# Experts: scattering rows in groups of eight sequences into a region per expert, and the first layer computed transposed

### Which function is being tuned?

```python
def _L0_ffn_ref(x, W1, b1, W2, b2, Wr, br):
    ...
    logits = x @ Wr + br                    # (32, 100, 8)
    idx = jnp.argmax(logits, axis=-1)
    probs = jax.nn.softmax(logits, axis=-1)
    gates = jnp.take_along_axis(probs, idx[..., None], axis=-1)[..., 0]
    ...
    for ei in range(e):                     # 8 experts
        h = jax.nn.gelu(xf @ W1[ei] + b1[ei], approximate=False)   # 128 -> 512
        y = h @ W2[ei] + b2[ei]                                    # 512 -> 128
        mask = (idxf == ei).astype(xf.dtype)
        out = out + y * (gf * mask)[:, None]
    return out.reshape(b, s, d)

x = x + _L0_xattn_ref(_layernorm(x, axis=-1), ...)
x = x + _L0_ffn_ref(_layernorm(x, axis=-1), L0_ffn_W1, L0_ffn_b1, L0_ffn_W2, L0_ffn_b2, L0_ffn_Wr, L0_ffn_br)
x = x + _L1_attn_ref(_layernorm(x, axis=-1), ...)
```

### What does the change do?

- Each expert gets a region of 3328 rows in `routed` (`REGION`), so a token's row is the region's start plus its rank in the expert, and needs no total. Routing goes in four groups of eight sequences (`normalise`, `choose`, `rank`), and a group's eight scatters may be issued when its rows are known.
- Instead of filling all of `routed` ahead, 128 spare rows are stored behind each expert's last token once the counts are known, and 7 tiles of spare rows at the end of the tensor.
- Sync loads one tile at a time, at a row that it reads from `tile_row`.
- The first product has the weights as the stationary operand, in four pieces, and gives the hidden tile transposed. GELU adds the bias, now one value per partition, and writes it to SBUF from PSUM. The four transposes, their copy and VectorE's bias addition are gone; VectorE copies the tile's expert's weights and bias (128 x 516) into one of four buffers. ScalarE copies the transposed input instead of VectorE.
- The bias of the first layer is loaded by eight DMAs of 512 single elements, instead of one broadcast of 2 MB.

In the diff a long run of removed lines is cut to its first line, since these lines stand above.

```diff
+REGION = NB * S + 128
...
     E, F, FQ = 8, 512, 4
...
     TILES = (NB * S + E * (TILE - 1)) // TILE
+    IDLE = TILES - MOST
     G = 4
+    GS = 8
+    WB = F + FQ
     with ExitStack() as ctx:
         sp = Space(nc, ctx, "ex")
         sb, sem = sp.sb, sp.sem
-        w1, w2 = sb("w1", [D, E * F]), sb("w2", [D, E, FQ, D])
-        b1row, b2row = sb("b1row", [TILE, E * F]), sb("b2row", [TILE, E * D])
+        w1, w2 = sb("w1", [D, E, WB]), sb("w2", [D, E, FQ, D])
+        b2row = sb("b2row", [TILE, E * D])
+        w1now = [sb(f"w1now{i}", [D, WB]) for i in range(4)]
...
-        tile_expert = sb("tile_expert", [1, TILES], I32)
...
+        tile_expert, tile_row = sb("tile_expert", [1, TILES], I32), sb("tile_row", [1, TILES], I32)
+        w_in, scattered, filled = sem("w_in"), sem("scattered"), sem("filled")
+        routed = nc.dram_tensor("routed", (E * REGION + IDLE * TILE, D + 1), F32, kind="Internal").ap()
+        answers = nc.dram_tensor("answers", (NB * S + (E + IDLE) * TILE, D), F32, kind="Internal").ap()
...
             @block.sync
...
-                sync.wait_ge(zero_set, 1)
-                sync.dma_start(routed.rearrange("(p r) d -> p (r d)", p=TILE),
-                               spare_rows[:, :, :].rearrange("p r d -> p (r d)")).then_inc(zeroed, 16)
+                sync.dma_start(region[:, :], ins["c_region"]).then_inc(r_in, 16)
                 for h in range(2):
                     half = slice(4 * h, 4 * h + 4)
-                    sync.dma_start(w1[:, :].rearrange("p (e f) -> p e f", e=E)[:, half, :],
-                                   ins["L0_ffn_W1"][half].rearrange("e d f -> d e f")).then_inc(w_in, 16)
+                    sync.dma_start(w1[:, half, 0:F], ins["L0_ffn_W1"][half].rearrange("e d f -> d e f")).then_inc(w_in, 16)
                     sync.dma_start(w2[:, half, :, :], ins["L0_ffn_W2"][half].rearrange("e (j p) o -> p e j o", p=D))\
                         .then_inc(w_in, 16)
-                for dst, name in ((b1row, "L0_ffn_b1"), (b2row, "L0_ffn_b2")):
-                    sync.dma_start(dst[:, :], ins[name].rearrange("(a e) f -> a (e f)", a=1)
-                                   .broadcast_to([TILE, dst.shape[1]])).then_inc(w_in, 16)
+                sync.dma_start(b2row[:, :], ins["L0_ffn_b2"].rearrange("(a e) f -> a (e f)", a=1)
+                               .broadcast_to([TILE, E * D])).then_inc(w_in, 16)
+                with nc.allow_non_contiguous_dma(reason="4096 single elements, once"):
+                    for e in range(E):
+                        sync.dma_start(w1[:, e, F:WB], ins["L0_ffn_b1"][e].rearrange("(f p) -> p f", p=D)).then_inc(w_in, 16)
+                sync.wait_ge(spare_set, 1)
+                sync.dma_start(routed[E * REGION:E * REGION + IDLE * TILE].rearrange("(j p) d -> p j d", p=TILE),
+                               spare_rows[:, E:E + IDLE, :]).then_inc(filled, 16)
+                sync.wait_ge(tails_ready, 1)
+                for e in range(E):
+                    at = sync.value_load(tail_row[0:1, e:e + 1], min_val=0, max_val=E * REGION - TILE)
+                    sync.dma_start(routed[bass.ds(at, TILE)], spare_rows[:, e, :]).then_inc(filled, 16)
             @block.tensor
             def _(pe):
-                pe.wait_ge(r_in, 112)
...
+                pe.wait_ge(r_in, 128)
+                def count(g):
+                    flat = pick[:, g * GS:(g + 1) * GS, :].rearrange("p n e -> p (n e)")
+                    pe.wait_ge(picked, g + 1)
+                    at_least(pe, counts_read, g - 1)
+                    pe.matmul(counts[g % 2][0:S, 0:GS * E], before[:, :], flat, start=True, stop=True)
+                    pe.matmul(counts[g % 2][0:S, GS * E:2 * GS * E], ones[:, :], flat, start=True, stop=True)\
+                        .then_inc(counted, 1)
+                for k in range(NB + 1):
+                    if k < NB:
+                        pe.wait_ge(ln_done, k + 1)
+                        at_least(pe, xT_read, k - 1)
+                        pe.transpose(turned[k % 2][:, 0:S], xn[:, k, 0:D], st.ident[0:S, 0:S]).then_inc(xT_ready, 1)
+                    n = k - 1
+                    if n >= 0:
+                        g, i = n // GS, n % GS
+                        pe.wait_ge(xT_read, n + 1)
+                        if i == 0:
+                            at_least(pe, lg_read, g - 1)
+                        pe.matmul(lg[g % 2][0:S, i * E:(i + 1) * E], xnTs[n % 2][:, :], wr[:, :], start=True, stop=True)\
+                            .then_inc(lg_ready, 1)
+                        if i == GS // 2 and g > 0:
+                            count(g - 1)
+                count(NB // GS - 1)
             @block.scalar
             def _(act):
                 act.wait_ge(moments, 1)
                 act.activation(std[:, :], var[:, :], ACT.Sqrt).then_inc(std_ready, 1)
...
+                for n in range(NB):
+                    act.wait_ge(xT_ready, n + 1)
+                    at_least(act, lg_ready, n - 1)
+                    act.activation(xnTs[n % 2][:, :], turned[n % 2][:, 0:S], ACT.Copy).then_inc(xT_read, 1)
+                act.wait_ge(picked, NB // GS)
+                act.activation(logits[:, :, :], logits[:, :, :], ACT.Exp).then_inc(exp_done, 1)
             @block.gpsimd
             def _(pool):
-                def step(t):
...
                 for n in range(NB):
+                    if n % GS == 0:
+                        pool.wait_ge(rows_ready, n // GS + 1)
                     pool.indirect_dma_start(routed, bass.IndirectOffsetOnAxis(ap=row[:, n:n + 1], axis=0),
                                             xn[:, n, :], None).then_inc(scattered, 16)
...
             def _(dve):
                 link = Chain(dve, chain)
                 dve.memset(ones[:, :], 1.0)
-                link(dve.memset(spare_rows[:, :, :], 0.0))
...
+                link(dve.memset(spare_rows[:, :, :], 0.0))
+                dve.memset(past[:, :, 0:1], 1.0)
+                dve.memset(past[:, :, E + 1:E + 2], 0.0)
                 dve.wait_ge(std_ready, 1)
                 link(dve.reciprocal(st.rstd[:, :], std[:, :]))
-                dve.wait_ge(r_in, 112)
-                dve.tensor_copy(spare_rows[:, :, D], spare[:, :]).then_inc(zero_set, 1)
+                dve.wait_ge(r_in, 128)
+                dve.tensor_copy(spare_rows[:, :, D], spare[:, :]).then_inc(spare_set, 1)
+                dve.tensor_copy(upto[:, 0, :], region[:, 0:E])
                 dve.tensor_copy(xn[:, :, D], token[:, :])
-                def step(t):
...
+                def normalise(g):
+                    for n in range(g * GS, (g + 1) * GS):
+                        dve.tensor_scalar(xn[:, n, 0:D], st.xs[:, n, :], st.mean[:, n:n + 1], st.rstd[:, n:n + 1],
+                                          ALU.subtract, ALU.mult).then_inc(ln_done, 1)
+                def choose(g):
+                    now = slice(g * GS, (g + 1) * GS)
+                    def over_experts(v):
+                        return v[:, now].rearrange("p (n a) -> p n a", a=1).broadcast_to([S, GS, E])
+                    def over_sequences(v):
+                        return v[:, :].rearrange("p (a e) -> p a e", a=1).broadcast_to([S, GS, E])
+                    dve.wait_ge(lg_ready, (g + 1) * GS)
+                    dve.tensor_tensor(logits[:, now, :], lg[g % 2][0:S, 0:GS * E].rearrange("p (n e) -> p n e", n=GS),
+                                      over_sequences(brow), ALU.add).then_inc(lg_read, 1)
+                    dve.wait_ge(lg_read, g + 1)
+                    link(dve.tensor_reduce(best[:, now], logits[:, now, :], AX.X, ALU.max))
+                    dve.tensor_tensor(logits[:, now, :], logits[:, now, :], over_experts(best), ALU.subtract)\
+                        .then_inc(shifted, 1)
+                    dve.wait_ge(shifted, g + 1)
+                    link(dve.tensor_scalar(pick[:, now, :], logits[:, now, :], 0.0, None, ALU.is_equal))
+                    link(dve.tensor_tensor(pick[:, now, :], pick[:, now, :], over_sequences(pref), ALU.mult))
+                    link(dve.tensor_reduce(best[:, now], pick[:, now, :], AX.X, ALU.max))
+                    dve.tensor_tensor(pick[:, now, :], pick[:, now, :], over_experts(best), ALU.is_equal)\
+                        .then_inc(picked, 1)
+                def rank(g):
+                    now = slice(g * GS, (g + 1) * GS)
+                    dve.wait_ge(counted, g + 1)
+                    for i in range(GS):
+                        n = g * GS + i
+                        link(dve.tensor_tensor(upto[:, n + 1, :], upto[:, n, :],
+                                               counts[g % 2][0:S, (GS + i) * E:(GS + i + 1) * E], ALU.add))
+                    dve.tensor_tensor(place[:, now, :], upto[:, now, :],
+                                      counts[g % 2][0:S, 0:GS * E].rearrange("p (n e) -> p n e", n=GS), ALU.add)\
+                        .then_inc(counts_read, 1)
+                    dve.wait_ge(counts_read, g + 1)
```

(114 more changed lines are left out.)

148 lines of the change are left out of this document (20 added, 128 removed).

### What did one profiled run look like?

One profiled execution on the slowest core, in us unless ns is written; L12 is line 12 of the kernel. 1 busy time (PEld: TensorE's weight loads), 2 busy tenths in 40 slices (PEclk: granted clock), 3 DMA queues, 4 the chain that ended last, 5 costly groups with the idle time before them and its releaser, 6 DMA issues. The chain is left out here.

```text
span 1692.9 us, 40732 instructions
## 1 busy us (share of the span) xinstructions
PE 1386.2 (82%) x13158; PEld 1029.3 (61%) x13159; DVE 971.1 (57%) x3134; ACT 661.6 (39%) x1754; POOL 392.9 (23%) x649
## 2 busy tenths in 40 slices
PE   0799994999999979997239749999959999998453
PEld 0466653788888868886216525555537777775222
DVE  4577773555555535656414455555546666665876
ACT  0233331655566536664114313333324444442053
POOL 1455540000000005553443312222200000000022
PEclk9999996999999979997559959999979999998555
DMA  2000001000000000003311100000022222220001
GB/s 59 1 2 0 0 1 42 15 13 14 20 12 13 2 8 8 7 7 102 131 41 51 61 18 2 0 0 0 1 78 71 88 80 77 87 88 1 14 0 39
DMA packets 38433, 53.16 MB, mean 31 GB/s; under 512 B 10952, under 2 KB 28596, under 8 KB 38060
## 3 DMA queue, kind: packets, MB, share of 16 engines
q1 hardware_dynamic: 32834, 45.51, 8.7%
q0 software_dynamic: 3456, 5.20, 1.0%
q10 hardware_dynamic: 2026, 1.02, 0.2%
HBM read 44.20 MB, written 7.50 MB: 31 GB/s over the span
## 5 line engine op out<-in xcount | busy, mean ns | idle before, releaser
L846 DVE CUSTOM_DVE_ANT_0 xa_probs<-xa_psum,xa_mask_add 100x420 f32<-100x420 f32 x128 | 76.2, 595 | 143.5 <-PE xa_psum L747 134.2
L500 POOL TENSOR_TENSOR a_split<-a_qk,all_headmask 128x400 f32<-128x400 f32 x128 | 107.5, 860 | 188.0 <-ACT a_qk L354 185.5
L771 PE MATMUL xa_psum<-xa_probsT,xa_rows 105*128 105x100 f32 x1024 | 135.2, 275 | 0.0
L771 PEld LDWEIGHTS xa_psum<-xa_probsT,xa_rows 105*128 105x128 f32 x1024 | 124.6, 192 | 0.0
L361 ACT ACTIVATE a_probsT<-a_psum 100x800 f32<-100x800 f32 x64 | 53.6, 837 | 167.8 <-PE a_psum L297 167.8
L747 PE MATMUL xa_psum<-xa_ctxT,xa_qT 128*100 128x420 f32 x256 | 112.9, 524 | 0.0
L1457 PE MATMUL cp_h_bank<-cp_probsT,cp_rows 128*128 128x100 f32 (+1 forms) x768 | 106.9, 278 | 0.0
L1488 ACT ACTIVATE cp_probs<-cp_sbank,cp_low 100x512 f32<-100x512 f32 (+1 forms) x96 | 62.9, 656 | 107.0 <-DVE cp_low L1567 107.0
L1438 PE MATMUL cp_sbank<-cp_ctxT,cp_qT 128*100 128x512 f32 (+1 forms) x192 | 97.1, 588 | 1.3 <-ACT cp_probs L1488 1.1
L1457 PEld LDWEIGHTS cp_h_bank<-cp_probsT,cp_rows 128*128 128x128 f32 (+1 forms) x768 | 95.6, 191 | 3.2
L817 ACT ACTIVATE xa_probsT<-xa_psum 105x400 f32<-105x400 f32 x128 | 64.3, 503 | 80.8 <-PE xa_psum L759 80.8
(11 more groups left out here) (402 smaller groups left out, 3458.0 us busy)
## 6 DMA issues: line engine op xcount, KB each, us to landing
cp_rows<-in_ctx SPq DMA_DIRECT2D x32, 704.0 KB
xa_rows<-in_ctx SPq DMA_DIRECT2D x16, 210.0 KB
routed<-er_spare_rows SPq DMA_DIRECT2D x1, 2064.0 KB, 7.5
ex_xin<-routed SPq DMA_DIRECT2D x8, 258.0 KB
ex_w<-in_L_ffn_W SPq DMA_DIRECT2D x2, 1024.0 KB
ex_b1row<-in_L_ffn_b SPq DMA_DIRECT2D x1, 2048.0 KB
ex_back<-answers SPq DMA_DIRECT2D x4, 400.0 KB
xb_rows<-in_ctx SPq DMA_DIRECT2D x16, 52.5 KB
```

The lines of the kernel that those rows point to most:

```text
L500: ins = pool.tensor_tensor(split[slot][:, w, :, :], q[:, w:w + 1, :].broadcast_to([D, HG, S]), st.headmask[:, :].rearrange("p (g a) -> p g ...
L771: i = pe.matmul(out_bank(plan, h // 4)[:, (h % 4) * S:(h % 4 + 1) * S], rows_in[slot4][0:size, c, :], probsT[u.phase(2)][0:size, c, :], st ...
L846: dve.tensor_tensor_reduce(probs[s4][:, 0:plan.keys], score_bank(plan, t)[0:S, 0:plan.keys], mask_add[t.phase(2 * H) // H][:, 0:plan.keys] ...
```

### How long did it take before?

| what | us |
|---|---|
| time, median of 3 runs (lowest to highest) | 1693.82 (1691.89 to 1695.27) |
| the profiled execution's own time / its span | 1694.5 / 1692.9 |
| first DMA of the routing program issued (L1009) | 784.3 |
| first sequence normalised (L1105) | 791.3 |
| rows known (L1169), first scatter issued (L1084) | 826.3, 827.6 |
| first and last load of routed tiles issued (L1201) | 872.0, 933.4 |
| last store of answers issued (L1329), first reload of answers (L1217) | 963.9, 966.2 |

### Did it help?

The edit saved 2.9% of the run time.

The new kernel takes 1643.8 us (median of 4 runs, 1642.9 to 1646.4) against 1694.6 of the kernel before beside it: ratio 0.9705, 95% interval 0.9689 to 0.9720. That is 50.7 us faster, where 36.8 were forecast, and 1.2 us under the forecast range, whose edge of 1645 us lies within the interval (1641.8 to 1647.1 us). The profiled execution took 1642.9 us, its span is 1641.1 us.

What follows compares the result with a forecast made beforehand. The prediction took the experts' stage as bound by GpSimd in one stretch and TensorE in the next. 1693.8 - 23.5 (scatters) - 12.8 (tile loop) - 2 (drain) = 1655.5, rounded up to 1657 us, range 1645 to 1676.

Steps and rivals of the forecast that it cites:

- mechanism for the scatters: Experts' stage, routing: scatters start near 804 us and run through on GpSimd while later groups are routed; first load 23.5 us earlier.
- mechanism for the tile loop: Tile loop, TensorE the limit at 2.60 us per tile: hidden transposes vanish, 0.40 of 0.60 us credited, minus 12.8 us.
- rounding up: Whole kernel: the sum of 1655.5 us was raised to 1657 for slower new transfers.
- My estimate of 12 us for the first group: Routing: normalising two groups, then choosing, counting and ranking, from 791.3 us, puts the first scatter at about 804.
- the later groups: Routing on VectorE: each needs some 9 us against 10.3 for its eight scatters, so GpSimd runs through.
- The slower case: Tile-feeding queue: bias transfers and tail fills hold it until after 890 us, loop at 2.6 us, about 1705; slower: 0.05.
- the 2 us of the drain: End of the tile loop: two pipeline steps less in the drain give 2 us.
- My caution about more weight loads: Tile loop on TensorE: overlapping rows and more weight loads, so only 0.40 of 0.60 us per tile was credited.

### Why was the prediction wrong: a loop bound by TensorE's sequencer was taken for one bound by its array?

The kernel became 50.7 us faster, 1694.6 to 1643.8, and two independent causes share that about equally. Early scatters and a shorter routing are 27.3 us: with the old compute loop and its bias load in the new kernel, the time was 1666.6 against 1693.9 us. The new compute loop is the other 22.8 us, and it has two causes of its own: the four transposes of the hidden tile are gone, and so is one register read per tile, which had kept TensorE's sequencer (the part that works through its program, register reads and waits included) behind the array. The forecast was 36.8 us, 1657 with a range from 1645 to 1676. Its direction and its mechanism for the scatters held, and its mechanism for the tile loop only in part. Of the 13.9 us that it fell short, 10.1 are the loop with its start and drain (24.9 us where 14.8 were forecast), 2.4 the routing, and 1.5 were added by rounding up.

**Scatters while later groups are routed: right.** The forecast said that GpSimd's 32 scatters would run through from the first group's rows, and that the first tile's load would come 23.5 us earlier. Measured from the routing's first DMA, it came 25.9 us earlier. With all scatters held back until all rows were known, the kernel took 1664.0 us, so 20.1 us of the gain are the overlap. The other 6 us are the routing itself, 36.1 instead of 42.2 us up to the last rows; sequences are normalised 4.5 us after its first DMA instead of 7.0, since VectorE's clearing of the spare rows is shorter (1.67 instead of 3.50 us) and no longer stands ahead of the moments. The other 3.5 us of the 6 were not taken apart. My estimate of 12 us for the first group was close to the 11.5 us from the first normalising to its rows (785.7 to 797.2); the later groups took 7.3, 7.3 and 5.3 us, where I had 9, and either is less than the 10.3 of a group's scatters.

**The loads as a danger: right that they would do no harm.** The slower case was that 4096 single-element transfers and the tail fills hold the queue that feeds the tiles. The price of about 1705 us that I gave it was too low by its own terms: a first load 18 us later than the 872.0 of before, and a loop at the old pace, make about 1710 with the 2 us of the drain taken off. The trace has the eight bias transfers issued between 796.5 and 803 us and the last tail fill at 826.2, while the last scatter is issued at 837.7. In the loop a tile's load lands 1.8 us after its issue, and from the third tile on TensorE does not wait for a load.

**The tile loop: this is the step that failed.** The forecast took TensorE to be the limit at 2.60 us per tile and reckoned only with the busy time of its array, of which 0.60 us of transposes per tile vanish: 0.40 of it was credited, 12.8 us, with 2 us more for the drain. Measured from the first load to the first reload of answers, the loop became 24.9 us shorter: 18.6 between the first and the last tile's transpose, 5.2 in the drain, and 1.1 in the wait for the first tile, whose load is now 64.5 KB instead of 258. The array's part came out near its measured size, which was partly luck, since 0.40 was a discount and not a reading: the hidden transposes took 0.44 us per tile, and the first product costs about the same in either form, 0.89 us by starts in the new one, and in the old one 0.95, or 0.86 where no gap stands ahead of it. What was missed is that the array did not bind the loop before. With one of TensorE's two register reads of the expert number left out per tile (the second product then took the weights of another tile, by instructions of the same shape), the old kernel fell from 1694.4 to 1687.4 us. Its tiles in the hardware loop took 2.44 us on average instead of 2.74, its last ones 2.30, which is the sum of the tile's products without a gap and so the pace of the array, and the span from first to last transpose fell from 77.5 to 70.7 us. So, by one trace of each kernel, at least 6.7 of the 18.6 us were the sequencer's. At most the other 11.9 are the array's, and the forecast had that part, 12.8, and nothing else.

The opposite change agrees: an unused read added to the new kernel gave 1657.7 instead of 1643.8 us. And the place of the read has no part in it: moved ahead of the input's transpose, or ahead of the second product, it left the old kernel's time at ratios of 0.9999 and 1.0001. In the second case the gap of 0.28 us in front of the first product vanished, and the second product began 0.21 us later behind the transposes and took 0.10 us longer. My first explanation, that the read cost something only because little work was queued at its place, is refuted by these two runs. The change removed that read, and my forecast did not count it: the weights are now picked by VectorE's copy, so the first product has a fixed address.

The evidence stood in the profile before. From 900 to 920 us TensorE was busy for 18.48 of 20 us, and of its 3.2 us of idle time in front of the first product from 880 us on 1.9 were put down to "issue" and 0.5 to another engine. That word should have raised the question of the sequencer, and the change should have been asked what it takes from the sequencer, not only what it takes from the array. The busy time even hides most of it. In those 20 us 107 products are recorded, 15 to a tile, so a tile took about 2.8 us; with one read fewer 122 are. And when the read was only moved ahead of the input's transpose, the busy time rose to 19.36 us with the same 107 products and the same kernel time.

My caution about more weight loads was not needed either. The new first product has eight weight loads per tile instead of two, and TensorE still runs 17 pairs of load and product in 1.90 us, 0.11 each, without a gap. The Trainium skill, page "TensorE: Matmul & The Clock Gate", section "Step-by-step: what each phase is for", says that weight loads are pulled ahead of products in flight; the trace agrees, with both units busy for 20.00 of 20.00 us at a granted clock of 1.00.

What stays open: how the sequencer's time divides among the reads, the waits against the loop counter and the address arithmetic. The change took from TensorE's program, with the read, one of eight waits per tile and the address computed from the register; no run tried these apart. The old kernel's tiles ahead of the hardware loop went at 2.30 to 2.45 us with both reads and those inside it at 2.74, so being in that loop has a share, and no run took it away alone. Nor was it tried which part of the old loop's longer drain, 13.6 against 8.4 us, comes from its two further pipeline steps.

### What carries over to other kernels?

Before a term is taken from the busy time of a TensorE loop, its idle time is to be read, and its products counted against the pace at which they run without a gap: where they fall short, the releaser is "issue" and no engine is late, the sequencer is to be suspected. The gain of a change is then the distance from the present pace to the new one's limit, not the array time of the instructions that it removes. A run with one read or wait fewer settles it. Register reads that pick weights by a number in memory are better placed on an engine with time to spare, here VectorE, which copies the weights in 0.44 us beside the loop. For a chain of small indirect DMAs the number to predict by is when the first one can go: their 40 us did not change, and a start 20.0 us later made the kernel 20.1 us slower.

### What did the runs show of the hardware that was not expected?

- A register read on TensorE cost the new loop about half a microsecond per tile: with one read more a tile took 2.46 us on average against 1.90 in the hardware loop, and 2.17 against 1.89 in the last three, unrolled tiles. Since the new loop had slack of unknown size, these 0.56 and 0.28 us are lower bounds of the read. One read fewer gave the old hardware loop 0.30 us per tile (2.74 to 2.44), a lower bound too, as many of its tiles then ran at the array's 2.30.
- The gap need not show where the read is. It lay in front of the first product when the read stood there (0.36 to 0.39 us from the transpose, where 0.11 is the least), and also when it stood ahead of the transpose (0.31 to 0.32); it lay in front of and within the second product when both reads stood together. That it shows where TensorE runs out of issued work is my reading, and no view shows that directly.
- Scatters of 100 rows kept their 980 ns each on GpSimd and their distance of 1.3 us, also from 797 to 807 us, when weight loads and fills held the DMA engines at a busy share of 0.83.
